# Two fused transformer layers on one core: setup of the first sequence in halves, probability products of four key blocks in one row

### Which function is being tuned?

```python
x = L0_attn_x                                   # (4, 512, 128)
xn = _layernorm(x)
x = x + _L0_attn_ref(xn, ...) + _L0_ffn_ref(xn, ...)
xn = _layernorm(x)
x = x + _L1_attn_ref(xn, ...) + _L1_ffn_ref(xn, ...)

# layer 0 attention
Q = _rmsnorm(Q, qn_w); K = _rmsnorm(K, kn_w)    # per head, after the projections
attn = softmax(Q @ K^T / sqrt(8)); out = attn @ V
out = out * sigmoid(gate); return out @ Wo + bo
# layer 0 experts: silu(xf @ Wg) * (xf @ Wu) @ Wd for the top 2 of 16, and one shared expert for all
# layer 1 attention: plain, no norm and no gate; experts: top 2 of 8, hidden size 352
```

### What does the change do?

- `PV` is one stage for all four key blocks of a head group where it was two stages of two blocks; the probabilities have five buffers where they had four, and each block's buffer is released by itself.
- The first sequence's setup: half of the normalization moves from ScalarE to VectorE (`XV`), squares go to GpSimd (`SX`), root and scaling go in halves (`SH`, `NH`), the first bf16 part is made straight from PSUM (`HI`), `RE` works from PSUM, and the three parts of q and k are sent each by its own transfer.
- Constants are set in other places (`CZ`, `CS`, `VS`), and only the first `XT` keeps its matmuls with zeros.
- The space for descriptors of GpSimd's transfers is set to 8192.
- The orders of all engines and of the score buffers are new.

```diff
-PROBS = 4
-PER = 2
-PAIRS = J // PER
+PROBS = 5
-CONSTS = 2
+CONSTS = 1
-AT_WORK = {('XT', 0): 33, ('QV', 0, 0): 5, ('QV', 0, 1): 3, ('QV', 0, 2): 3, ('XT', 1): 3, ('QK', 0, 0): 12,
-           ('QV', 1, 1): 3, ('QV', 1, 2): 3, ('QV', 1, 3): 3, ('RK', 0): 33, ('M', 0, 0, 0): 16, ('XT', 2): 6}
+AT_WORK = {('XT', 0): 33}
 ORDER = {
     "PE": """
-XT QV4 SU SG XT SG QK2 QV4 RK M5 QK M2 SD XT M QK M2 SU M5 XT M6 NT QV M QV M3 SD M QV2 M E M E M2 E M E4 M2
-E3 PV E M NT M2 E2 M E M E M E M PV E2 M QK E3 QK M E M3 QV M2 E2 QV M E3 M3 PV M4 NT M E3 M2 E M2 QV M2 E PV
...
-E M E3 M E M E PV E M2 E M E M E5 PV NT E9 PV AT E9 PV E7 PV2 AT
+XT QV4 SU SG QK2 XT QV4 SG RK SD SU XT M2 QK M2 QK M7 QV M9 NT QV M3 QV M QV M XT E M E4 M2 E M E M E3 M2 E3 M
+E M4 E2 NT M2 PV E2 M E5 M SD M3 E3 QK E2 M2 E2 M2 E M QK M QV M E M QV M2 NT M4 PV M E M E2 M E2 M2 E XG M E
...
+M E5 M4 E M2 NT E M E M E5 M PV E M E M E M E2 M E M E3 M E M E AT E7 NT PV E4 AT E11 PV E8 PV AT
     "DVE": """
-LN2 QV SJ QV2 SJ QV SJ2 NM GA2 HAND QV RE2 QV2 PT QV RT PT RW LN SL SS LN NM M17 SW M QV M2 QV M3 SD M QV M3
+CZ LN XV CS LN QQ QV QQ QV QQ SJ QQ SJ3 NH2 LN QV RE QV RE PT HAND PT QV4 RT GA RW GA SS SL SD NM LN M16 SW QV
     "POOL": """
-LN2 SQ LN GA SC2 BO LN SC2 GA MP BO SC PT2 SQ BO MP SC BO SC2 MP2 PT2 MP SQ GA SC2 GA3 SC MP SC4 GA2 SC MP GA3
+LN SX4 LN VS SQ BO LN GA SC3 BO SC LN MP PT2 SC BO2 MP SQ SC GA SC2 MP PT MP PT SQ GA MP GA3 SC3 GA MP GA SC
...
@@ SP, PW and RF @@
-                    for a in range(2):
+                    if A == 0:
+                        for k, made in enumerate((hi_done, mid_done, parts_done)):
+                            for a in range(2):
+                                sp.wait_ge(made, a + 1)
+                                sp.dma_start(hbm["parts"][0, a, k], parts[:, a, k]).then_inc(parts_out[a], 16)
+                    for a in range(2 if A >= 1 else 0):
                         sp.wait_ge(parts_done, 2 * A + a + 1)
...
-                        sp.wait_ge(p_used, ((A - 1) * G + g + 1) * PAIRS)
+                        sp.wait_ge(p_used, ((A - 1) * G + g + 1) * J)
@@ PE, QK and PV @@
-                        pe.wait_ge(qkn_done, A + 1)
                         for j in range(J):
+                            if j % 2 == 0:
+                                pe.wait_ge(qkn_done, A + 2 if A >= 1 else j // 2 + 1)
...
-                    for j in range(PER * p, PER * p + PER):
+                    for j in range(J):
                         k = (A * G + g) * J + j
                         for a in range(HG):
                             pe.wait_ge(*emptied(("E", A, g, j, a)))
...
-                    last.then_inc(p_used, 1)
+                        last.then_inc(p_used, 1)
@@ ACT @@
-                    for j in range(J):
+                    for j in range(J if A >= 1 else J // 2):
                         k = J * seq(A) + j
                         last = nc.scalar.activation(xn[:, k, :], x[:, k, :], ACT.Identity, scale=rstd[:, j:j + 1],
                                                     bias=shift[:, j:j + 1])
...
+                    if A == 0:
+                        sc.wait_ge(*filled(("QK", 0, a)))
+                        nc.scalar.activation(parts[:, a, 0], slot[plan.ring["QK", 0, a]][:, 0:N], ACT.Copy,
+                                             scale=norm_w[:, a:a + 1]).then_inc(hi_done, 1)
...
+                elif kind == "SH":
+                    h = stage[1]
+                    if h == 0:
+                        sc.wait_ge(first_in, 48)
+                    sc.wait_ge(ms_done, h + 1)
+                    nc.scalar.activation(rms[:, J * h:J * (h + 1)], mean_sq[:, J * h:J * (h + 1)], ACT.Sqrt,
+                                         scale=1.0 / HD, bias=norm_w[:, 2:3]).then_inc(rms_done, 1)
...
-                        sc.wait_ge(p_used, (k - PROBS) // PER + 1)
+                        sc.wait_ge(p_used, k - PROBS + 1)
@@ DVE @@
+                elif kind == "CZ":
+                    nc.vector.memset(probsT[:, 0], 0.0).then_inc(consts_set, 1)
...
+                elif kind == "XV":
+                    ve.wait_ge(rstd_done, 1)
+                    for j in range(J // 2, J):
+                        last = nc.vector.tensor_scalar(xn[:, j, :], x[:, j, :], rstd[:, j:j + 1], shift[:, j:j + 1],
+                                                       ALU.mult, ALU.add)
+                    last.then_inc(xn_done, 1)
...
+                    ve.wait_ge(sx_done, j + 1)
...
+                elif kind == "NH":
+                    h = stage[1]
+                    ve.wait_ge(rms_done, h + 1)
+                    of_half = rms[:, J * h:J * (h + 1)]
+                    link(nc.vector.reciprocal(of_half, of_half))
+                    both = qk_tok[:, J * h * D:J * (h + 1) * D].rearrange("p (x d h) -> p x d h", d=HD, h=H)
+                    nc.vector.tensor_tensor(both, both, of_half.unsqueeze(2).broadcast_to([P, J, HD, H]), ALU.mult)\
+                        .then_inc(qkn_done, 1)
...
-                    nc.vector.tensor_tensor(rest[:, a], qk[:, a], parts[:, a, 0], ALU.subtract).then_inc(rest_done, 1)
+                    k = plan.ring["QK", 0, a]
+                    nc.vector.scalar_tensor_tensor(out=rest[:, a], in0=slot[k][:, 0:N], scalar=norm_w[:, a:a + 1],
+                                                   in1=parts[:, a, 0], op0=ALU.mult, op1=ALU.subtract).then_inc(free[k], 1)
@@ GpSimd @@
+                elif kind == "SX":
+                    j = stage[1]
+                    gp.wait_ge(qq_done, j + 1)
+                    of_tile = qk_tok[:, 2 * j * D:2 * (j + 1) * D]
+                    nc.gpsimd.tensor_tensor(squares[:].rearrange("p a t -> p (a t)")[:, 2 * j * D:2 * (j + 1) * D],
+                                            of_tile, of_tile, ALU.mult).then_inc(sx_done, 1)
@@ the program @@
-    nc = bacc.Bacc("TRN2", target_bir_lowering=False, num_devices=1)
+    nc = bacc.Bacc("TRN2", target_bir_lowering=False, num_devices=1, dynamic_dma_scratch_size=8192)
```

More of the change, by code:

```diff
@@ L93 @@
[L93 to L102, removed]
@@ new lines @@
+M2 E AT E M E QV E M E NT GU M XG E QV M E2 XG M2 E GU E M2 E M E PV M E2 M E M2 E3 M DN E SU M E3 SG E2 M NT
+GU E RK DN XG PV E M E M E M E GU AT E M2 E SU M E2 XG E QK M E M SG QK M2 E2 OT M XG M E M2 OY M E2 DN M3 E
+NT M GU M PV M E2 M SD E2 M DN E M3 E2 M2 E2 GU E M4 E XG SD E M2 E M GU NT XG E M DN E M4 DN E M2 GU M4 PV M
+E3 M3 E M E XG E M E M DN NT E M E M E M E DN M E3 M2 GU M XG M E M2 GU E M2 E M E PV M E NT M2 E4 M2 XG M E M
+DN E M E2 GU M E2 M2 E2 M AT E M2 E2 M PV M NT E M E M2 E2 M E AT M E2 XG E M E2 DN M E GU E3 PV M E2 M E OT
@@ new lines @@
+XG E2 XN DN E XT E NT E QK E4 HI E4 RT E GU E2 HI E4 XG E2 QK E GU E QK E DN E XG NT E3 DN E2 GU E PO E3 NT E8
+DN E9 OT E2 NT E13 XG E3 GG E PO E3 UU GG E UU GG UU NT E5 HI E DN E2 XG E2 XN E XT E9 HI E PO QK NT GG UU GG
+UU GG UU OT E2 HI DN E4 XN QK E XT E8 NT XG E GG2 UU2 RT HI UU GG DN E10 QK E4 XG E NT E GG UU3 E GG E GG E3
+HI E2 PO DN E2 NT E XG E4 QK E5 UU GG E GG E UU GG UU NT E4 DN E11 XG PO E2 NT GG UU GG UU GG UU E6 DN E12 NT
+E XG E GG HI E UU GG UU E GG UU E5 DN E6 NT E6 XG E3 GG PO E GG UU2 E GG UU E DN E2 NT E11 XG E4 GG PO UU GG
@@ new lines @@
+M2 QV M2 QV M12 QV M6 SS M NM M5 SD M2 GS M5 QV2 GS M GS M15 AT M2 QV2 M RT GA M3 SS M GA M6 RW M2 NM GA SL GA
+M3 HAND M3 GA AT M8 OY GA M SW GA M6 SD M9 GA M4 SD M6 GA M4 GA M7 GS M12 GA M GA M15 AT M2 HAND GA M6 AT YC M
+LN GA M HAND M6 OY M8 VG M2 YC M LN GA M5 VG M2 AT M3 VG M2 VG M2 RT M3 RW GA M2 SL M3 GA M14 GA M14 AT M8 OY
+M4 SW M6 GA YC M GA M GA M4 AT M LN M9 YC M AT M GA M GA2 M4 OY LN M7 VG M VG M3 VG M3 VG M RT M GA HAND M2
+GA2 M RW M23 GA M3 GA2 SL SW M21 GA2 HAND GA M3 AT M7 GA M GA M GA M11 AT M8 GA3 M3 XA M6 HAND M13 GA2 M2 GA
@@ L147 @@
+WL2 XL WL2 RF NT YS PW WL2 YS RF XL WL YS WL NT WL3 NT XL RF YS WL4 XL YS WL RF YS NT YS PW RF NT WL YS WL2 XL
+NT WL RF XL WL2 NT XL RF WL2 XL WL2 NT PW RF WL4 NT YS2 RF2 WL2 NT XL WL PW WL RF WL NT WL XL YS RF WL YS NT
+WL4 NT RF XL YS WL3 XL NT YS XL RF WL3 NT RF YS XL WL2 RF WL NT WL PW WL2 XL WL NT WL RF YS WL RF NT WL4 RF NT
+OUT XL YS WL2 RF YS2 NT RF YS NT OUT NT2 OUT2
 """,
@@ L181, in stages_of @@
         return [(kind, A) for A in range(1, B)]
-    if kind in ("SJ", "QV"):
-        return [(kind, A, j) for A in seqs for j in range(J)] if kind == "QV" else [(kind, j) for j in range(J)]
-    if kind in ("RE", "MI"):
-        return [(kind, a) for a in range(2)]
+    if kind == "QV":
+        return [(kind, A, j) for A in seqs for j in range(J)]
+    if kind in ("QQ", "SX", "SJ"):
+        return [(kind, j) for j in range(J)]
+    if kind in ("RE", "MI", "SH", "NH"):
+        return [(kind, half) for half in range(2)]
+    if kind in ("CZ", "CS", "VS", "XV"):
+        return [(kind, 0)]
     if kind in ("VG", "QK", "HI", "PT"):
@@ L191, in stages_of @@
         return [(kind, A, g, j, a) for A in seqs for g in range(G) for j in range(J) for a in range(HG)]
-    if kind == "PV":
```

(91 more changed lines are left out.)

129 lines of the change are left out of this document (58 added, 71 removed).

### Where does the old version spend its time?

How to read it: one execution, slowest core, us unless ns; L and a number is a source line. 1 busy time by engine, 2 the same in 40 slices (tenths; PEclk the granted TensorE clock), 3 DMA queues, 4 the chain that set the end, 5 groups by cost and what they waited for, 6 DMA issues and landing times.

```text
span 605.2 us, 12040 instructions
## 1 busy us (share of the span) xinstructions
PE 573.0 (95%) x3727; PEld 316.3 (52%) x3727; DVE 484.4 (80%) x1075; ACT 421.7 (70%) x827; POOL 312.6 (52%) x428
## 2 busy tenths in 40 slices
PE   7758999989999989999999999999999999999996
PEld 5534233455754546443645675575566477555431
DVE  7998899988878998988876889966647868668862
ACT  3424767887888877777776756758767477666795
POOL 7167925447556754386577422665075643023352
PEclk9968799999999998999999999999999999999999
DMA  7261452365455733446545556545655656423211
GB/s 268 68 234 56 132 166 84 111 207 158 145 162 163 203 95 110 137 152 197 190 139 161 162 156 206 173 148 184 199 150 157 208 156 202 161 78 96 82 50 44
DMA packets 68382, 90.03 MB, mean 149 GB/s; under 512 B 8416, under 2 KB 55264, under 8 KB 67808
## 3 DMA queue, kind: packets, MB, share of 16 engines
q1 hardware_dynamic: 64224, 80.87, 43.2%
q0 software_dynamic: 4096, 8.40, 4.7%
HBM read 66.04 MB, written 22.81 MB: 147 GB/s over the span
## 4 chain that ended last, share of the span: by engine, by line
PE 44%; ACT 2%; DVE 2%; issue 1%; POOL 1%; POOLq 0%
PE pv_ps L675 9%; PE slot L624 9%; PE slot L647 9%; PE slot L662 9%; PE slot L637 5%; ACT probsT L813 2%; PE slot L604 1%; PE slot L569 1%; PE slot L683 1%; DVE mx L1069 0%; DVE inv L1087 0%; PE slot L556 0%; PE slot L655 0%; DVE att L1093 0%; DVE inv L1083 0%
## 5 line engine op out<-in xcount | busy, mean ns | idle before, releaser
L1069 DVE TENSOR_REDUCE mx<-slot 128x1 f32<-128x512 f32 x512 | 320.6, 681 | 70.1 <-PE slot L647 69.2
L813 ACT ACTIVATE probsT<-slot 128x512 f32<-128x512 f32 x512 | 276.2, 606 | 78.7 <-PE slot L662 74.7
L647 PE MATMUL slot<-k_stack,q_stack 72*128 72x512 bf16 x512 | 168.2, 385 | 1.9 <-DVE mx L1069 1.2
L662 PE MATMUL slot<-q_stack,k_stack 75*128 75x512 bf16 x512 | 166.8, 383 | 2.0 <-DVE mx L1069 1.3
L675 PE MATMUL pv_ps<-probsT,v 128*32 128x512 f32 x1024 | 124.9, 605 | 0.2 <-ACT probsT L813 0.2
L1183 POOL TENSOR_TENSOR hid<-th,up 128x512 f32<-128x512 f32 (+2 forms) x56 | 71.0, 1273 | 93.8 <-DVE th L926 56.3
L647 PEld LDWEIGHTS slot<-k_stack,q_stack 72*128 72x128 bf16 x512 | 49.3, 98 | 76.0 <-issue 23.5
L662 PEld LDWEIGHTS slot<-q_stack,k_stack 75*128 75x128 bf16 x512 | 48.7, 98 | 71.6 <-issue 26.5
L1160 POOL DMA_INDIRECT xs_hbm<-xn,index x64 | 64.6, 1009 | 27.5 <-issue 13.7
L1171 POOL DMA_INDIRECT yg<-ys_hbm,index x64 | 61.8, 966 | 27.2 <-issue 20.3
L624 PEld LDWEIGHTS slot<-xgT,wbuf 128*128 128x128 f32 (+1 forms) x552 | 65.8, 182 | 3.9 <-issue 0.3
(11 more groups left out here) (137 smaller groups left out, 551.1 us busy)
## 6 DMA issues: line engine op xcount, KB each, us to landing
wbuf<-in_experts SPq DMA_DIRECT2D x46, 544.0 KB, 4.8
q_stack<-parts_hbm SPq DMA_DIRECT2D x32, 288.0 KB
k_stack<-parts_hbm SPq DMA_DIRECT2D x96, 96.0 KB
wbuf<-in_experts SPq DMA_DIRECT2D x62, 128.0 KB, 2.1
parts_hbm<-parts SPq DMA_DIRECT2D x16, 384.0 KB, 4.0
xg<-xs_hbm SPq DMA_DIRECT2D x24, 256.0 KB, 3.3
ys_hbm<-ys SPq DMA_DIRECT2D x24, 256.0 KB, 3.7
xs_hbm<-probsT SPq DMA_DIRECT2D x2, 2048.0 KB, 7.2
```

Source lines behind the costliest of these rows:

```text
L647: nc.tensor.matmul(ps[:, 0:N], q_stack[0:STACK, h, j * P:(j + 1) * P], k_stack[0:STACK, h, :], start=True, stop=True).then_inc(slot_full, 1)
L662: nc.tensor.matmul(ps[:, 0:N], k_stack[0:STACK + MAXROWS, h, j * P:(j + 1) * P], q_stack[:, h, :], start=True, stop=True).then_inc(slot_fu ...
L813: nc.scalar.activation(probsT[:, k % PROBS, a, :], ps[:, 0:N], ACT.Exp, scale=SCALE).then_inc(slot_free, 1)
L1069: nc.vector.tensor_reduce(mx[:, g, u // J, u % J:u % J + 1], ps[:, 0:N], AXIS.X, ALU.max)\
```

### How long did it take before?

| what | value |
|---|---|
| time, median of 3 runs (lowest to highest) | 605.97 us (603.51 to 608.92) |
| profiled execution's own time | 607.1 us |
| its span in the profile | 605.2 us |
| mean granted TensorE clock | 0.978 |
| TensorE busy | 573.0 us (95%) |
| VectorE busy | 484.4 us (80%) |
| ScalarE busy | 421.7 us (70%) |
| GpSimd busy | 312.6 us (52%) |

### What was expected?

TensorE, 97 to 100% busy from 140 to 580 us, was taken as the bound. Merged rows 6.4 us, less 1.5 for starved engines, plus 4.5 for the setup made 9.4 us, some 596.5 us; range 588 to 606 us.

### What happened to the run time?

Change in run time: -1.6%.

The changed kernel takes 597.83 us (median of 4 runs, 595.26 to 598.27) against 605.71 us of the kernel before in the same comparison: ratio 0.9842, 95% interval 0.9807 to 0.9877.

A forecast was written before the change was run, and what follows sets the result against it.

The forecast's parts named there:

- Merged rows: Probability products: rows go from 64 to 32, each saving 0.20 us of entry and exit on TensorE, 6.4 us.
- The danger named against it: Long rows starve nearly full VectorE, smaller descriptor space delays routed rows: about 613 us; slower by over 1% at 0.10.
- second half of that danger: Indirect transfers: the smaller descriptor space delays routed rows, losing more at experts; part of the case of about 613 us.
- Setup: First sequence's setup: k's last part comes about 5 us sooner, counted as 4.5 us kept to the end.
- TensorE mostly waits before 60 us: Start of the kernel: TensorE mostly waits before 60 us, and bounds the kernel from 140 to 580 us.
- Kept to the end because TensorE never catches up: From setup to the kernel's end: the 4.5 us won in the setup stay whole, as TensorE never catches up.

### Why was the prediction right on the time, and on which steps it was wrong?

The forecast was 596.5 us (588 to 606), from 606; measured were 597.83 us, a ratio of 0.9842 (0.9807 to 0.9877). The main causes of the 7.9 us are two of like size: the probability products of four key blocks in one row (4.2 us by the medians, 4.5 to 4.9 by the ratios) and the first sequence's new setup (3.9 to 4.0 us, 4.0 to 4.4 by the ratios), each known to some 3 us. Both pay only on the changed kernel's new orders, which by themselves are worth nothing that can be measured.

**Merged rows: right, in mechanism and size.** The forecast was 0.20 us for every entry and exit of a row, 32 of them gone, 6.4 us of TensorE, less 1.5 us for engines starved by longer rows: 4.9 us. Measured: 3.64 us for a row of 32 records against twice 1.92 us, and TensorE's busy time on these products 118.1 us against 124.9. With only the rows of the changed kernel cut in two again it took 602.0 us instead of 597.8; with the old setup under it as well, 606.0 instead of 601.8: 4.2 us both times, from four kernels, each timed in another job. A row packs four heads' products, 32 output rows each, where the scores beside it use all 128. The Trainium skill, "TensorEngine Tiling (Array Packing)", section "Key Properties", says that changing the tiling mode drains TensorE; the 0.20 us for each row agree with that, though no run here parts the drain from other costs of a row.

**The danger named against it, long rows that starve the other engines: real, but not in this kernel.** In the changed kernel ScalarE's idle time ahead of the exponentials fell from 78.7 to 61.5 us and VectorE's ahead of the maxima from 70.1 to 59.7. With its rows alone cut in two these were 58.4 and 64.2 us, so the long rows themselves cost ScalarE 3 us of idle time and VectorE none. The same rows on the orders of before, the second row of each pair simply made twice as long, took 661.16 us, 54 us above before. VectorE then waited 116.1 us for scores and ScalarE 115.2 us; TensorE stood up to 2.48 us for a score buffer, and behind that gap ran at half clock. By the traces most of the loss is the clock's: TensorE's busy time grew by 37 us with the same matmuls, at a mean granted clock of 0.931 instead of 0.978, and its idle time by 20 us. The forecast had priced this danger at 613 us, by 0.5 us of starving for each row and no term for the clock. Fifth buffer and smaller descriptor space alone were 606.77 us, ratio 1.0003 (0.9971 to 1.0034), so of the second half of that danger (later transfers of routed rows) nothing shows here.

**Setup: the size was right, the step that led to it was wrong.** The forecast said that k's last part comes about 5 us sooner, that the first scores follow it, and that 4.5 us are kept since TensorE never catches up. The last part did start 5.65 us sooner (21.25 us instead of 26.90). The first scores did not follow: 35.78 us instead of 36.08. They wait behind the router in TensorE's list, and their maxima wait in VectorE's list, which is busy 21 of the 22 us from 20 to 42 before and after. The first maximum came 2.4 us sooner (39.85 us instead of 42.22). The forecast's reading that TensorE mostly waits before 60 us was also off: it was busy 44 of these 60 us, its matmuls with zeros among them. What bounds the start is VectorE's queue of work, not the parts. The test: this setup on the orders of before took 607.65 us, ratio 1.0001, first maximum at 42.23 us where it was 42.22; with the clock held up by matmuls with zeros 607.19 us, ratio 1.0007, first maximum at 41.36 us. On the new orders the same setup is worth 3.9 to 4.0 us (601.77 against 597.83, and 606.0 against 602.0). There the old setup left VectorE idle for 4.3 of the 22 us, and the first maximum came at 47.10 us instead of 39.85. Of these 7.25 us, 4.7 are idle time of VectorE that is gone and 2.5 are work that it no longer has. So the gain is not "parts sooner" but "VectorE's list with fewer holes and less in it", and that needs the list that was made for it. "Kept to the end because TensorE never catches up" was too strong too: 7.25 us at the first maximum became 3.9 us at the end. The traces show where most of it went: the lead was 7.6 us at the first exponential and 4.65 us at the 17th. There TensorE was busy 95% of the time in the changed kernel at a granted clock of 0.68 (15.99 us for this stretch), and with the old setup the clock was 1.00 (13.03 us). That the 4.5 us forecast meets the 4 us measured is thus luck in part: a larger lead was won by another way, and some 3 us of it were lost to the clock.

**What the forecast left out: the new orders.** It gave them no term. Alone they took 606.0 us, ratio 0.9989 (0.9967 to 1.0012), so a term of zero was right, but only by effects that cancel: in the profiled executions they put the first maximum 4.1 us later (46.29 instead of 42.22) and shorten the way from there to the end by 7.0 us (556.0 instead of 563.0). The profiled spans differ by 2.9 us where the medians differ by 0.6, so only the sign of each is safe. Part of the later start is that this kernel lacks 90 of the matmuls with zeros; taking them out of the kernel before moved its first maximum by 1.1 us and gave a ratio of 1.0022. That both other parts are zero or ruinous without them is what no term of a sum can say.

**The matmuls with zeros and the six transfers: no part of the gain.** TensorE's granted clock fell to 0.71 (20 to 42 us) and 0.60 (42 to 60 us) without the matmuls with zeros; the forecast had set this inside its 4.5 us. With them back it was 0.92 and 0.72, and the kernel took 598.32 us, ratio 0.9827 (0.9779 to 0.9874), the same within the intervals. The Trainium skill, "TensorE: Matmul & The Clock Gate", section "What's actually happening", says that the throttled state is the default and activity releases it; the rows with the zeros out and back agree. From 20 to 42 us, which VectorE fills, the lower clock costs nothing that shows. Where TensorE has no slack it does cost, as behind the first exponential above; the zeros, which all stand ahead of that, did not lift the clock there (0.50 from 62 to 74 us with them). With q and k sent in one transfer each the ratio was 0.982 (0.9782 to 0.9858), no difference shown.

**Open.** That the clock takes some 3 of the start's 7.25 us is read from two traces; no run held the clock up in that stretch, and why it falls there in one kernel and not in the other is not shown. Nor is it shown which places of the new lists make the long rows harmless; that they do is. On the orders of before the long rows were tried in one place only, so a better place with those orders is not ruled out.

### What carries over to other kernels?

Where engines follow fixed lists that lock through a few shared buffers, price a change on the list that it will run in: the same merged rows were worth 4 to 5 us on one set of orders and cost 54 us on another. Before moving something sooner, ask which engine's queue stands between it and its user; if that engine is busy 95% of the stretch, as VectorE was here, the time is lost there unless its list is mended too. Read a lead at several places down the trace and not only at its start, with the granted clock of each stretch beside it. A count of a fixed cost for each group, from the durations of groups of 16 and 24 records in one trace, gave the busy time within 10% here (6.4 us against 6.8), and two thirds to three quarters of it came out as time.

### What did the runs show of the hardware?

- Every row of packed products costs 0.20 us beside its 0.86 us for eight records: 1.92 and 2.78 us for 16 and 24 records before, 3.64 us for 32 after.
- A gap of 2.48 us on TensorE in the middle of the kernel was followed by matmuls at half clock (0.61 us instead of 0.39, and 2.07 us instead of 1.05 for eight fp32 records), so a stall was paid twice. In that kernel, with long rows on the old orders, TensorE's busy time was 610.5 us instead of 573.0 for the same 3727 records.
- A lower TensorE clock cost nothing that shows where VectorE was the full engine (0.71 or 0.92 from 20 to 42 us, VectorE busy 21.1 or 21.0 of 22 us), and about 3 us where TensorE was busy 95% of the stretch (0.68 against 1.00: 15.99 us against 13.03 from the first to the 17th exponential).
- Setting the space for the descriptors of GpSimd's indirect transfers to 8192, together with a fifth buffer of probabilities, changed nothing that can be measured (ratio 1.0003, 0.9971 to 1.0034), with 128 such transfers in the kernel.
